# Moving scaling and summing between VectorE, ScalarE and GpSimd in the rounds of a dynamic-convolution kernel

## The chip, the cores and the metric

The kernel runs on one Trainium2 chip, on all 8 cores of it. Each core gets its own launch of the same program. The metric is the device time of the slowest core in microseconds (us). Engines are named as the profile names them: PE is TensorE, ACT is ScalarE, DVE is VectorE, POOL is GpSimd, SP is SyncE.

## The reference

The input is x, 32 images of 128 channels and 48 x 48 pixels (N = 2304). Two residual blocks follow each other:

```
x = x + L0_conv(gn(x))
x = x + L1_attention(gn(x))

gn:  groups of 4 channels;  (v - mean) / sqrt(var + 1e-5) over group and pixels
L0:  f = relu(Wc x + bc)                        32 channels
     dynW = a 3x3 kernel per channel, made from the image's mean and from its maxima in 3x3 blocks
     out = Wf (depthwise conv(f, dynW) + b_ad) + bf
L1:  q, k, v from 8 heads of 16; 64 landmarks = means of 36 consecutive tokens
     attn1, attn2, attn3 = softmaxes of q.kl, ql.kl, ql.k
     out = attn1 @ pinv(attn2) @ (attn3 @ v) + a 33-tap convolution of v;  then w_out, b_out
pinv: 6 Newton-Schulz steps, started from the transpose divided by
      max(column sums) * max(row sums), taken over ALL images and heads
```

The pseudo-inverse's starting factor is a maximum over all 32 images. So every core computes the first block and attn2 of all 32 images, and only the rest of attention is done for its own 4 images.

## The kernel before, in words

The program has three phases: the convolution phase (all 32 images, then the first projections of the core's own images), the pseudo-inverse phase, and the attention phase. The change touches the first alone.

**Rounds.** The convolution phase is a software pipeline. Each engine has a list of steps written out by hand, `one(t)` for t = -3 to 30, and `last_rounds` for t = 31. In round t several images are worked on at once: image t+3 is read for maxima (DVE `maxima`, L436), squares (ACT L656) and half sums (POOL L276); image t+2 gets its statistics and dynamic weights; image t+1 is convolved; image t gets its output projection and residual (DVE L404); image t-1 has its x1 squared (ACT L668) and summed by segments (POOL L283 and L289, then DVE L464, giving `lsum`, 64 segment sums); image t-2 has its second normalisation factor and landmarks; image t-3 has its landmark scores and their softmax. Images alternate between two or five buffers. Each engine does its list in order, and only semaphores tie the engines together.

**The chain in a round that the change touches.**

- ACT `image_mean` (L661) sums the half sums into `st`; ACT `x1_mean_` (L673) sums `lsum` into `st` and scales by 1/N, with an accumulator that is read by a second instruction.
- PE `group_stats` (L884) multiplies `st` by the group matrix. It waits for both means and for the squares. It stands between the second and third piece of `f_chunk` (L856), whose results ACT takes out in `f_out` (L683), three pieces a round.
- DVE `statistics` (L410 to L417) makes the variances; `centre` (L425, L427) the centred maxima. POOL `rstd` (L294) raises the two variances to the power -1/2.
- DVE `scale` waits for `rstd`. It writes `wcs` = the 128 x 32 weights times the factor (L443), which PE needs in `select` (L891) and in the next round's `f_chunk`, and `xl` = (lsum - gseg) * factor, 128 x 64 (L448), which PE needs in `landmarks` (L908). For the core's own images it copies the factors too (L446, L447).
- POOL waits for `wcs` and `xl` before it goes on with `x1_half_2` (L289), the second halving of the segment sums, then `image_half` (L276), `normalise` (L309), a memset in rounds 0 to 10 (L392), and in the next round `spread_keys` (L303) and `x1_half_1` (L283).
- ACT `softmax_exp` (L709) takes four exponentials of 128 x 64, each with an accumulator for its sum, so each is followed by an accumulator read. DVE `softmax_factor` (L479) takes the reciprocals of the four sums.
- DVE `tap_factors` (L454 to L459) makes the table for PE `tap_weights` (L899); every fourth round has a `column_sums` on PE (L931) and a `column_max` on DVE (L484).

ACT's order in a round is: image mean, x1 mean, three f pieces, x1 square, exponentials, y copy, image square, y copy, dynamic weights, landmarks copy. DVE's is: residual 0 and 1, statistics, centre, maxima 0, scale, score maximum (L474), residual 2 and 3, landmark sums (L464), tap factors, softmax factor, maxima 1 and 2.

Of the kernel before, what the change touches and what calls it, by code (L numbers as in the profile page):

```python
# [16 lines left out]
KK = 3  # L17
# [120 lines left out]
def phase_conv(nc, g):  # L138
# [8 lines left out]
    with ExitStack() as ph:  # L147
# [16 lines left out]
        gm2, g2, v2, r2, mhalf = (t_(n, [C, 2]) for n in ("gm2", "g2", "v2", "r2", "mhalf"))  # L164
        gseg = t_("gseg", [C, 1])
# [15 lines left out]
        st_ps, st_var, st_rstd = (s("st_" + n) for n in ("ps", "var", "rstd"))  # L181
# [81 lines left out]
        def _(pool):  # L263
# [57 lines left out]
            p.memset(mhalf[:], -0.5)  # L321
            p.memset(st[:], 0.0)
# [46 lines left out]
            def one(t):  # L369

                if t >= B - 1:
                    if t == B - 1:
                        last_rounds()
                    return
                if here(t - 3):
                    spread_keys(t - 3)
                if here(t - 1) and t - 1 < B - 1:
                    x1_half_1(t - 1)
                if here(t + 2) or here(t - 2):
                    rstd(t)  # L380
# [16 lines left out]
        def _(dve):  # L397
# [9 lines left out]
            def statistics(t):  # L407

                dve.wait_ge(st_ps, turn(t))
                v.tensor_copy(gm2[:], pS[:, 0:2])  # L410
                v.tensor_scalar(gseg[:], pS[:, 1:2], float(SEG), None, ALU.mult)
                if here(t + 2):
                    v.tensor_scalar(nfb[:], pS[:, 0:1], -1.0, None, ALU.mult)
                v.drain()
                v.scalar_tensor_tensor(g2[:], pS[:, 0:2], 1.0, gm2[:], ALU.mult, ALU.mult)
                v.drain()
                v.scalar_tensor_tensor(v2[:], pS[:, 2:4], EPS, g2[:], ALU.add, ALU.subtract).then_inc(st_var, 1)  # L417
                if here(t + 2):
                    centre(t + 2)

            def centre(n):
# [6 lines left out]
                                mean.to_broadcast([C, SLOTS_F, 2 * KK]), ALU.subtract)  # L428
# [9 lines left out]
            def scale(t):  # L438

                n, l = t + 2, t - 2  # L440
# [3 lines left out]
                if here(l):  # L444
                    if l >= FIRST:
                        v.tensor_copy(R2[:, l - FIRST:l - FIRST + 1], r2[:, 1:2]).then_inc(d_factors, 1)  # L446
                        v.tensor_scalar(NM2[:, l - FIRST:l - FIRST + 1], gm2[:, 1:2], -1.0, r2[:, 1:2], ALU.mult, ALU.mult).then_inc(d_factors, 1)  # L447
                    v.tensor_scalar(xl[:], lsum[:, l % 2, :], gseg[:], r2[:, 1:2], ALU.subtract, ALU.mult).then_inc(l_xl, 1)  # L448
# [11 lines left out]

            def landmark_sums(b):

                dve.wait_ge(x1_half, b + 1)
                v.tensor_reduce(lsum[:, b % 2, :], sum2[:], axis=AX.X, op=ALU.add).then_inc(x1_sums, 1)  # L464

            def last_sums(b):

                v.drain()
                v.tensor_reduce(lsum[:, 2, :], X1[:, b % MINE, :].rearrange("p (m s) -> p m s", s=SEG), axis=AX.X, op=ALU.add).then_inc(x1_sums, 1)

# [68 lines left out]
            def statistics_pair():  # L539
# [4 lines left out]
                v.tensor_copy(gm2[:], means)  # L544
                v.tensor_scalar(gsegp[:], means, float(SEG), None, ALU.mult)
# [5 lines left out]
            def scale_pair():  # L551
# [7 lines left out]
                v.scalar_tensor_tensor(NM2[:, first:first + 2], gm2[:], -1.0, r2[:], ALU.mult, ALU.mult)  # L559
# [11 lines left out]
            def last_rounds():  # L571
# [13 lines left out]
                scale(t)  # L585
# [25 lines left out]
            def one(t):  # L611
# [15 lines left out]
                if chain:  # L627
                    scale(t)
# [18 lines left out]
        def _(act):  # L647
# [9 lines left out]

            def image_mean(u):
# [44 lines left out]
            def softmax_exp(y):  # L703
# [58 lines left out]
            def last_rounds():  # L762
# [3 lines left out]
                x1_mean_(t - 2)  # L766
# [5 lines left out]
                x1_mean_(t)  # L772
                x1_mean_(t - 1)
# [24 lines left out]
            def one(t):  # L798
# [7 lines left out]
                if here(t - 2):  # L806
                    x1_mean_(t - 2)
# [3 lines left out]
                if here(t - 1) and t < B:  # L811
                    x1_square(t - 1)
                if here(t - 3):
# [15 lines left out]
        def _(pe):  # L829
# [1226 lines left out]
```

## Time and profile before

| what | value |
|---|---|
| median of 3 runs | 702.06 us (701.80 to 702.19) |
| the profiled execution's own time | 701.37 us |
| its span, slowest core | 699.6 us (cores 695.7 to 699.6) |
| busy: PE / weight loads | 626.8 us (90%) / 355.6 us (51%) |
| busy: DVE / ACT / POOL | 535.0 (76%) / 532.0 (76%) / 364.3 us (52%) |
| granted TensorE clock, mean | 0.991 to 0.996 |

The span runs from the first to the last instruction of a core; some 1.8 us of the device time lie outside it. Times below are microseconds from the span's start, on the slowest core (core 7). A timeline row has the start, the length, the engine, the line, the operation, the tiles, and in brackets the idle time just before it and what ended that.

### The profile page before, as it was taken

How to read it: one execution, taken by the hardware profiler on the slowest of the kernel's cores; microseconds unless marked ns; L12 is line 12 of the kernel's file. 1: busy time of each engine (PE TensorE's matmuls, PEld its weight loads, DVE VectorE, ACT ScalarE, POOL GpSimd, SP SyncE). 2: the span in 40 equal slices, each digit the busy share in tenths (PEclk: the TensorE clock that was granted, in tenths of full speed). 3: DMA queues.
4: the chain of work that ended last, by engine and by line, in shares of the span. 5: the costliest groups of instructions: out<-in, count | busy, mean ns of one | idle time of the engine just before them, and what ended most of it. 6: DMA issues, size and time to landing. Idle time of an engine off the chain costs nothing. (4 is left out here: it accounts for less than half of the span.)

```text
span 699.6 us, 18312 instructions; the slowest of 8 cores (695.7 to 699.6 us)
## 1 busy us (share of the span) xinstructions
PE 626.8 (90%) x7052; PEld 355.6 (51%) x7052; DVE 535.0 (76%) x1141; ACT 532.0 (76%) x1189; POOL 364.3 (52%) x341
## 2 busy tenths in 40 slices
PE   0899899889999999999699998999999999999996
PEld 0344444444444444445457887544654455445532
DVE  2698988888889888896595999568556855685567
ACT  3589999999999999998566997856575657565643
POOL 2489888988889888986643542032203220322002
PEclk9999999999999999999899999999999999999999
DMA  8433323362333323300000000000000000001001
GB/s 247 165 137 136 127 84 131 138 182 92 128 138 136 111 98 135 137 1 1 1 1 0 2 1 1 3 2 1 35 36 2 0 37 35 1 1 43 28 3 68
DMA packets 8086, 45.96 MB, mean 66 GB/s; under 512 B 704, under 2 KB 3008, under 8 KB 3520
## 3 DMA queue, kind: packets, MB, share of 16 engines
q1 hardware_dynamic: 8000, 44.79, 18.2%
q8 instruction: 57, 0.93, 0.6%
q14 instruction: 29, 0.24, 0.1%
HBM read 40.07 MB, written 4.72 MB: 64 GB/s over the span
## 5 line engine op out<-in xcount | busy, mean ns | idle before, releaser
L869 PE MATMUL PS<-c_FP,c_Wd 128*64 128x288 f32 x768 | 106.5, 411 | 0.7 <-ACT c_FP L683 0.7
L404 DVE SCALAR_TENSOR_TENSOR X<-PS,c_bias_o,XV 128x576 f32<-128x576 f32 x128 | 98.2, 803 | 2.2 <-PE PS L838 2.2
L276 POOL TENSOR_TENSOR c_hx<-XV 128x1152 f32<-128x1152 f32 x32 | 86.4, 2700 | 2.3 <-DVE c_wcs L443 2.0
L436 DVE TENSOR_REDUCE c_raw<-XV 128x3 f32<-128x768 f32 x96 | 86.9, 930 | 0.0
L1524 DVE TENSOR_REDUCE M<-PS 128x8 bf16<-128x512 f32 x72 | 46.4, 686 | 47.7 <-PE PS L1783 47.7
L856 PE MATMUL PS<-XV,c_wcs 128*32 128x384 f32 (+1 forms) x768 | 78.3, 498 | 1.2 <-ACT c_FP L683 0.5
L283 POOL TENSOR_TENSOR c_sum<-X 128x1152 f32<-128x1152 f32 x31 | 71.0, 2289 | 4.9 <-issue 4.6
L656 ACT ACTIVATE junk<-XV 128x2304 bf16<-128x2304 f32 x32 | 68.9, 2152 | 1.7 <-DMA XV<-in_x 1.4
L869 PEld LDWEIGHTS PS<-c_FP,c_Wd 128*64 128x64 f32 x768 | 51.4, 135 | 34.7 <-ACT c_FP L683 3.4
L683 ACT ACTIVATE c_FP<-PS,c_fb 128x384 f32<-128x384 f32 x96 | 53.7, 609 | 17.5 <-PE PS L856 17.4
L1476 POOL TENSOR_TENSOR X<-X,Z 128x384 f32<-128x384 f32 x23 | 23.0, 1000 | 82.5 <-ACT Z L1689 82.5
L668 ACT ACTIVATE junk<-X 128x2304 bf16<-128x2304 f32 x31 | 65.5, 2114 | 0.0
L1559 DVE RECIPROCAL rec<-PS 128x384 f32<-128x384 f32 x23 | 58.7, 2554 | 8.4 <-PE PS L1854 8.4
L1649 ACT ACTIVATE E<-PS 128x768 f32<-128x768 f32 x48 | 38.9, 823 | 34.2 <-PE PS L1828 34.2
L838 PE MATMUL PS<-c_Y,c_T 32*128 32x288 f32 x512 | 55.5, 447 | 0.0
L289 POOL TENSOR_TENSOR c_sum<-c_sum 128x576 f32<-128x576 f32 x31 | 40.7, 1312 | 25.4 <-DVE c_xl L448 24.8
L1641 ACT ACTIVATE E<-PS 128x1024 f32<-128x1024 f32 x36 | 36.9, 1025 | 14.9 <-PE PS L1762 14.8
L1349 POOL COPY VH<-XV 32x408 f32<-32x408 f32 (+1 forms) x24 | 11.9, 495 | 64.7 <-ACT XV L1671 63.2
L1173 POOL TENSOR_SCALAR V<-Q 128x512 f32<-128x512 f32 x24 | 20.4, 849 | 41.0 <-DVE Q L1215 22.3
L661 ACT ACTIVATE c_junkm<-c_hx 128x1152 bf16<-128x1152 f32 x32 | 38.9, 1214 | 0.7 <-POOL c_hx L276 0.7
L709 ACT ACTIVATE c_ex<-PS,c_nmx 128x64 f32<-128x64 f32 x120 | 35.9, 313 | 1.3 <-DVE c_nmx L474 1.1
L838 PEld LDWEIGHTS PS<-c_Y,c_T 32*128 32x128 f32 x512 | 26.4, 183 | 19.3 <-issue 19.2
(232 smaller groups left out, 1495.7 us busy)
## 6 DMA issues: line engine op xcount, KB each, us to landing
XV<-in_x SPq DMA_DIRECT2D x32, 1152.0 KB, 6.2
out<-X SPq DMA_DIRECT2D x3, 1152.0 KB, 4.2
out<-X SPq DMA_DIRECT2D x1, 768.0 KB, 3.4
c_T<-in_tables SPq DMA_DIRECT2D x1, 609.5 KB, 11.4
TM<-in_skew SPq DMA_DIRECT2D x1, 512.0 KB, 9.1
TNP<-in_skew SPq DMA_DIRECT2D x1, 384.0 KB, 11.6
out<-X SPq DMA_DIRECT2D x2, 192.0 KB, 1.9
K<-in_consts SPq DMA_DIRECT2D x1, 377.0 KB, 8.8
```

The lines of the kernel that those rows point to most:

```text
L276: p.tensor_tensor(hx[:], X[:, u % XRING, 0:N // 2], X[:, u % XRING, N // 2:N], ALU.add).then_inc(x_half, 1)
L283: p.tensor_tensor(sum1[:], seg[:, :, 0:SEG // 2], seg[:, :, SEG // 2:SEG], ALU.add)
L404: v.scalar_tensor_tensor(out_rows(X1[:, b % MINE, :], half, par), PS[:, O_BANK + par:O_BANK + par + 3:2, 0:YCOLS].rearrange("p h (i w) -> ...
L436: v.tensor_reduce(raw2[:, n % 2, KK * k:KK * (k + 1)], part, axis=AX.XY, op=ALU.max)
L656: a.activation(junk[:, int(u == 1)], src, ACT.Square, scale=N ** -0.5, accum_out=st[:, u % 2, 2:3])
L668: a.activation(sink, src, ACT.Square, scale=N ** -0.5, accum_out=st[:, b % 2, 3:4]).then_inc(x1_squared, 1)
L683: a.activation(FP[:, per * c:per * (c + 1), 1:WW + 1], PS[:, f_bank(c), F_COLS[c]].rearrange("p (i w) -> p i w", w=WW), ACT.Relu, bias=fb[ ...
L838: last = mm(PS[:, O_BANK + q, 0:YCOLS], wfz[rows, q, :], Y[rows, b % 2, YCOLS * half:YCOLS * (half + 1)], start=True, stop=True)
L856: last = mm(dst[:, WW * (first - per * c):WW * (last_ - per * c)], wcs[:, m % 2, :], rows[:, r0:r0 + 2 * (last_ - first) - 1:2, :], start= ...
L869: last = mm(PS[64 * h:64 * (h + 1), Y_BANK + half, Y_COLS], Wd[:, m % 2, 64 * dx:64 * (dx + 1)], FP[:, i0:i0 + 2 * per - 1:2, dx:dx + WW], ...
L1524: v.tensor_reduce(bass.AP(groups.tensor, groups.offset, [list(groups.ap[0]), [ROWS, PAIRS], [1, 2]]), PS[:, AUX[bank], :].rearrange("p (g ...
L1559: v.reciprocal(rec[:], PS[:, DEN_BANK, 0:CW]).then_inc(den_free, 1)
```

## The change

Sums and scales change engines, and POOL drops two waits:

- The sum of the 64 segment sums (was ACT `x1_mean_`, Copy with scale 1/N and accumulator) becomes a DVE `tensor_reduce` in `total`, behind a drain, right after `landmark_sums` or `last_sums`. The factor 1/N moves into `per_n` and into constants of `statistics`, `own_factors` and `statistics_pair`.
- The sums of the exponentials (was the accumulator of ACT's four activations) become one DVE `tensor_reduce` of 128 x 4 x 64 in `softmax_factor`, with a drain behind it. The pair of last images keeps its accumulators.
- `wcs` and `xl` are now written by ACT (`factors`), as Copy with a per-partition scale, right after `x1_square`. DVE centres the landmarks first (`lcen`, in `statistics`), and no longer makes `gseg` but in the last round. For t = 31 DVE still scales `xl` (`last_scale`).
- POOL no longer waits for `wcs` and `xl` after `rstd`. PE's `select` waits for `n_centred` as well.

```diff
@@ POOL one(t)
                 if here(t + 2) or here(t - 2):
                     rstd(t)
-                if here(t + 2):
-                    wait(n_xs, t + 3)
-                if here(t - 2):
-                    wait(l_xl, t - 1)
@@ DVE statistics(t)
-                v.tensor_copy(gm2[:], pS[:, 0:2])
-                v.tensor_scalar(gseg[:], pS[:, 1:2], float(SEG), None, ALU.mult)
+                v.tensor_tensor(gm2[:], pS[:, 0:2], per_n[:], ALU.mult)
+                if t == B - 1:
+                    v.tensor_scalar(gseg[:], pS[:, 1:2], float(SEG) / N, None, ALU.mult)
...
+                if here(t - 2) and t < B - 1:
+                    v.scalar_tensor_tensor(lcen[:], pS[:, 1:2].to_broadcast([C, LM]), -float(SEG) / N, lsum[:, t % 2, :], ALU.mult, ALU.add).then_inc(l_cen, 1)
@@ DVE scale(t) becomes own_factors(t): nothing but R2 and NM2 of the core's own images
-                dve.wait_ge(st_rstd, turn(t))
-                if here(n):
-                    v.tensor_scalar(wcs[:, n % 2, :], wc4[:, 0:CM], r2[:, 0:1], None, ALU.mult).then_inc(n_xs, 1)
...
-                    v.tensor_scalar(xl[:], lsum[:, l % 2, :], gseg[:], r2[:, 1:2], ALU.subtract, ALU.mult).then_inc(l_xl, 1)
@@ DVE
+            def total(b, slot):
+
+                v.drain()
+                v.tensor_reduce(st[:, b % 2, 1:2], lsum[:, slot, :], axis=AX.X, op=ALU.add).then_inc(x1_mean, 1)
...
                 dve.wait_ge(l_exp, y + 1)
+                v.tensor_reduce(SM[:, y, :], ex[:], axis=AX.X, op=ALU.add)
+                v.drain()
                 v.reciprocal(RC[:, y, :], SM[:, y, :]).then_inc(l_rc, 1)
@@ ACT
+            def factors(t):
+
+                act.wait_ge(st_rstd, turn(t))
+                if here(t + 2):
+                    a.activation(wcs[:, t % 2, :], wc4[:, 0:CM], ACT.Copy, scale=r2[:, 0:1]).then_inc(n_xs, 1)
+                if here(t - 2):
+                    act.wait_ge(l_cen, t - 1)
+                    a.activation(xl[:], lcen[:], ACT.Copy, scale=r2[:, 1:2]).then_inc(l_xl, 1)
...
-            def x1_mean_(b):
-
-                act.wait_ge(x1_sums, b + 1)
-                a.activation(junkl[:, b % 2], lsum[:, 2 if b == B - 1 else b % 2, :], ACT.Copy, scale=1.0 / N, accum_out=st[:, b % 2, 1:2]).then_inc(x1_mean, 1)
@@ ACT softmax_exp(y)
-                    last = a.activation(ex[:, p, :], pL[:, 256 + LM * p:256 + LM * (p + 1)], ACT.Exp, bias=nmx[:, p:p + 1],
-                                        accum_out=SM[:, y, p:p + 1])
+                    last = a.activation(ex[:, p, :], pL[:, 256 + LM * p:256 + LM * (p + 1)], ACT.Exp, bias=nmx[:, p:p + 1])
@@ ACT one(t)
-                if here(t - 2):
-                    x1_mean_(t - 2)
...
                     x1_square(t - 1)
+                if here(t + 2) or here(t - 2):
+                    factors(t)
@@ PE select(n)
                 pe.wait_ge(n_xs, n + 1)
+                pe.wait_ge(n_centred, n + 1)
```

## Rows read from the trace of the kernel before

**Rows 1.** ACT's timeline: starts of the image mean, images 5, 7, 15, 31.
```profile
55.75 1.18 ACT L661 ACTIVATE c_junkm<-c_hx 128x1152 bf16<-128x1152 f32 x1
...
75.28 1.23 ACT L661 ACTIVATE c_junkm<-c_hx 128x1152 bf16<-128x1152 f32 x1
...
155.46 1.23 ACT L661 ACTIVATE c_junkm<-c_hx 128x1152 bf16<-128x1152 f32 x1
...
312.13 1.23 ACT L661 ACTIVATE c_junkm<-c_hx 128x1152 bf16<-128x1152 f32 x1
```

**Rows 2.** ACT's timeline, one round from image mean to image mean.
```profile
204.40 1.22 ACT L661 ACTIVATE c_junkm<-c_hx 128x1152 bf16<-128x1152 f32 x1
...
205.56 0.30 ACT L673 ACTIVATE c_junkl<-c_lsum 128x64 f32<-128x64 f32 x1
...
205.79 1.10 ACT L683 ACTIVATE c_FP<-PS,c_fb 128x384 f32<-128x384 f32 x2
207.39 0.58 ACT L683 ACTIVATE c_FP<-PS,c_fb 128x384 f32<-128x384 f32 x1 [0.50 <-PE PS L856]
...
209.98 0.30 ACT L709 ACTIVATE c_ex<-PS,c_nmx 128x64 f32<-128x64 f32 x1
210.18 0.20 ACT L709 ACTIVATION_READ_ACCUMULATOR c_ex<-PS,c_nmx 128x1 f32 x1
210.27 0.31 ACT L709 ACTIVATE c_ex<-PS,c_nmx 128x64 f32<-128x64 f32 x1
...
214.04 0.30 ACT L701 COPY c_qk<-PS 128x128 f32<-128x128 f32 x1
214.19 1.22 ACT L661 ACTIVATE c_junkm<-c_hx 128x1152 bf16<-128x1152 f32 x1
```

**Rows 3.** Waits, 50 to 390 us: who waited for whom; total, times, longest.
```profile
POOL c_sum L289 <- DVE c_xl L448: 24.8, 29, 1.1
DVE c_wcs L443 <- POOL c_r L294: 20.0, 27, 1.5
...
PE PS L884 <- ACT c_junkl L673: 11.8, 25, 0.6
```

**Rows 4.** DVE's timeline, statistics of three successive rounds, and scale.
```profile
206.51 0.16 DVE L410 COPY c_gm<-PS 128x2 f32<-128x2 f32 x1
...
206.65 0.15 DVE L413 TENSOR_SCALAR c_nfb<-PS 128x1 f32<-128x1 f32 x1
206.88 0.16 DVE L415 SCALAR_TENSOR_TENSOR c_g<-PS,c_gm 128x2 f32<-128x2 f32 x1
...
208.92 0.24 DVE L443 TENSOR_SCALAR c_wcs<-c_T,c_r 128x32 f32<-128x32 f32 x1 [0.60 <-POOL c_r L294]
...
209.30 0.42 DVE L474 TENSOR_REDUCE c_nmx<-PS 128x4 f32<-128x256 f32 x1
209.63 1.53 DVE L404 SCALAR_TENSOR_TENSOR X<-PS,c_bias_o,XV 128x576 f32<-128x576 f32 x2
...
226.08 0.16 DVE L410 COPY c_gm<-PS 128x2 f32<-128x2 f32 x1 [0.26 <-PE PS L884]
```

**Rows 5.** POOL's timeline in a round with a memset.
```profile
125.49 0.77 POOL L392 MEMSET VH<- 128x816 f32 x1
...
131.23 1.31 POOL L289 TENSOR_TENSOR c_sum<-c_sum 128x576 f32<-128x576 f32 x1 [0.84 <-DVE c_xl L448]
```

**Rows 6.** Groups by line of ACT: count, busy us, mean ns, idle before.
```profile
L1251 ACT COPY CQ<-PS 128x512 f32<-128x512 f32 x24 | 14.1, 586 | 2.1 <-PE PS L1282 1.6
L1244 ACT ACTIVATE AD<-PS,INV 128x512 f32<-128x512 f32 x4 | 2.8, 689 | 2.2 <-PE PS L1282 2.2
```

**Rows 7.** PE's timeline: select in the round of rows 2, and column sums.
```profile
210.00 0.38 PE L891 MATMUL PS<-c_wcs,c_XS 128*18 128x32 f32 x7
...
214.49 0.66 PE L931 MATMUL PS<-XALL,K 128*32 128x256 f32 x8
```

**Rows 8.** DVE's timeline, a drain beside POOL's work.
```profile
128.33 0.16 DVE L417 SCALAR_TENSOR_TENSOR c_v<-PS,c_g 128x2 f32<-128x2 f32 x1 [0.45 <-issue]
```

More of the change, by code:

```diff
@@ L163, in phase_conv @@
         st = t_("st", [C, 2, 4])
-        gm2, g2, v2, r2, mhalf = (t_(n, [C, 2]) for n in ("gm2", "g2", "v2", "r2", "mhalf"))
-        gseg = t_("gseg", [C, 1])
+        gm2, g2, v2, r2, mhalf, per_n = (t_(n, [C, 2]) for n in ("gm2", "g2", "v2", "r2", "mhalf", "per_n"))
+        gseg, lcen = t_("gseg", [C, 1]), t_("lcen", [C, LM])
         raw2 = t_("raw2", [C, 2, TAPS])
@@ L180, in phase_conv @@
         x_half, x_mean, x1_half, x1_sums, x1_mean, x1_squared = (s(n) for n in ("x_half", "x_mean", "x1_half", "x1_sums", "x1_mean", "x1_squared"))
-        st_ps, st_var, st_rstd = (s("st_" + n) for n in ("ps", "var", "rstd"))
+        st_ps, st_var, st_rstd, n_centred, l_cen = (s("st_" + n) for n in ("ps", "var", "rstd", "centred", "land"))
         n_xs, n_sel, n_t, n_wps, n_w = (s("n_" + n) for n in ("xs", "sel", "t", "wps", "w"))
@@ L321, in _ @@
             p.memset(mhalf[:], -0.5)
+            p.memset(per_n[:, 0:1], 1.0)
+            p.memset(per_n[:, 1:2], float(N) ** -2)
             p.memset(st[:], 0.0)
@@ L427, in centre @@
                 v.tensor_tensor(XS[:, :, 2 * KK:4 * KK], st[:, n % 2, 0:1].unsqueeze(2).to_broadcast([C, SLOTS_F, 2 * KK]),
-                                mean.to_broadcast([C, SLOTS_F, 2 * KK]), ALU.subtract)
+                                mean.to_broadcast([C, SLOTS_F, 2 * KK]), ALU.subtract).then_inc(n_centred, 1)
             def maxima(n, k):
@@ L436, in maxima, with own_factors, last_scale @@
                 v.tensor_reduce(raw2[:, n % 2, KK * k:KK * (k + 1)], part, axis=AX.XY, op=ALU.max)
-            def scale(t):
-                n, l = t + 2, t - 2
-                dve.wait_ge(st_rstd, turn(t))
-                if here(n):
-                    v.tensor_scalar(wcs[:, n % 2, :], wc4[:, 0:CM], r2[:, 0:1], None, ALU.mult).then_inc(n_xs, 1)
[L444 to L447, printed above, removed]
-                    v.tensor_scalar(xl[:], lsum[:, l % 2, :], gseg[:], r2[:, 1:2], ALU.subtract, ALU.mult).then_inc(l_xl, 1)
+            def own_factors(t):
+                l = t - 2
+                if FIRST <= l:
+                    dve.wait_ge(st_rstd, turn(t))
+                    v.tensor_copy(R2[:, l - FIRST:l - FIRST + 1], r2[:, 1:2]).then_inc(d_factors, 1)
+                    v.tensor_scalar(NM2[:, l - FIRST:l - FIRST + 1], gm2[:, 1:2], -float(N), r2[:, 1:2], ALU.mult, ALU.mult).then_inc(d_factors, 1)
+            def last_scale(t):
+                own_factors(t)
+                v.tensor_scalar(xl[:], lsum[:, t % 2, :], gseg[:], r2[:, 1:2], ALU.subtract, ALU.mult).then_inc(l_xl, 1)
             def tap_factors(n):
@@ L464, in landmark_sums @@
                 v.tensor_reduce(lsum[:, b % 2, :], sum2[:], axis=AX.X, op=ALU.add).then_inc(x1_sums, 1)
+                total(b, b % 2)
             def last_sums(b):
@@ L469, in last_sums @@
                 v.tensor_reduce(lsum[:, 2, :], X1[:, b % MINE, :].rearrange("p (m s) -> p m s", s=SEG), axis=AX.X, op=ALU.add).then_inc(x1_sums, 1)
+                total(b, 2)
             def score_max(l):
@@ L543, in statistics_pair @@
                 means, squares = (pS[:, 0:8].rearrange("p (i k) -> p i k", k=4)[:, :, k] for k in (1, 3))
-                v.tensor_copy(gm2[:], means)
-                v.tensor_scalar(gsegp[:], means, float(SEG), None, ALU.mult)
+                v.tensor_scalar(gm2[:], means, float(N) ** -2, None, ALU.mult)
+                v.tensor_scalar(gsegp[:], means, float(SEG) / N, None, ALU.mult)
                 v.drain()
@@ L558, in scale_pair @@
                 v.tensor_copy(R2[:, first:first + 2], r2[:])
-                v.scalar_tensor_tensor(NM2[:, first:first + 2], gm2[:], -1.0, r2[:], ALU.mult, ALU.mult)
+                v.scalar_tensor_tensor(NM2[:, first:first + 2], gm2[:], -float(N), r2[:], ALU.mult, ALU.mult)
             def score_max_pair():
@@ L584, in last_rounds @@
                 score_max(t - 3)
-                scale(t)
+                last_scale(t)
                 statistics_pair()
@@ L627, in one @@
                 if chain:
-                    scale(t)
+                    own_factors(t)
                 if here(t - 3):
@@ L771, in last_rounds @@
                 x1_square(t)
-                x1_mean_(t)
-                x1_mean_(t - 1)
                 norm(2)
@@ L805, in one @@
                     image_mean(t + 2)
-                if here(t - 2):
-                    x1_mean_(t - 2)
                 if here(t + 1):
```

## The prediction

> **What bounds the kernel now.** I first read the page, then the start of one ACT instruction per round over the whole convolution phase. The image mean of image 5 starts at 55.75, that of image 31 at 312.13 [rows 1]: 26 rounds in 256.4 us, 9.86 each. The phases behind these rounds are not touched, so the question is what one round costs. Two kinds of round must be kept apart. Between images 7 and 15 a round takes (155.46 - 75.28) / 8 = 10.02 us; the round of rows 2 takes 214.19 - 204.40 = 9.79, and nearly all the later ones do.
>
> Second view: ACT's timeline of one round [rows 2]. In 9.79 us ACT has one idle stretch, 0.50 before the third f piece. That piece comes from PE, whose group statistics stand before it and wait for ACT's own x1 mean, 0.47 each time on average (11.8 in 25) [rows 3]. So the loop is closed through ACT: image mean, x1 mean, statistics on PE, third piece, then everything else of ACT without a gap. ACT is the bound of the ordinary round. PE is not, since it waits there.
>
> Third view: the waits [rows 3] and DVE's timeline [rows 4]. DVE waits for POOL's power before it scales, 0.74 a round (20.0 in 27), and POOL then waits for that scaling, 0.86 a round (24.8 in 29). In an ordinary round both are slack. Where POOL has a memset of 0.77 as well [rows 5], POOL has no other idle time of that size than the 0.84, and its loop sets the round: this is the 10.02.
>
> **ACT, step by step.** *x1 mean out:* from 205.56 to the next instruction at 205.79 [rows 2], -0.23. The statistics on PE are released as much earlier, so the third piece is too, and the 0.50 of idle time stays. *Exponentials:* with its accumulator read one takes 210.27 - 209.98 = 0.29, of which the read's own step is 0.09. Without reads the step lies between 0.20 (the distance to the read now) and 0.16 (a duration of 0.31 less the 0.15 by which L701, which has no read behind it, is overlapped by the next: 0.30 long, next start 0.15 later) [rows 2]. I take 0.18: four times 0.11 is -0.44; bounds -0.36 and -0.52. *Two scales in:* nothing in this phase shows them. The nearest small step without a pointer operand is 0.14 to 0.15; a scale pointer adds 689 - 586 = 103 ns at 512 columns [rows 6]. For 32 columns I take 0.19, for 64 columns 0.22, together +0.41; bounds 0.34, and 0.57 if the pointer makes these instructions overlap by only the 0.10 or so that an exponential shows now (0.30 long, next start 0.20 later), since then 0.27 and 0.30 are left of 0.37 and 0.40. Their waits cost nothing: POOL's power ends by 208.92 [rows 4], and ACT comes to them at 209.98. Sum -0.23 - 0.44 + 0.41 = -0.26, so ACT's round is 9.53.
>
> Against this stands the Trainium skill, "ScalarE: Activation LUTs", section "What ACT_TABLE_LOAD costs": an activation takes about 186 ns plus 0.833 ns a column, each pointer operand adds about 93 ns, and neighbours overlap by about 93 ns. By that, an estimate, an exponential without its read still steps by 0.24 and the two scales cost 0.45, so the sum is -0.23 - 0.20 + 0.45 = +0.02 and ACT gains nothing. The trace agrees on the pointer's 0.10 [rows 6], and not on the overlap behind a plain copy, 0.15 [rows 2].
>
> **PE.** The weights used to be ready long before select, which starts at 210.00 [rows 7]. Now ACT starts to write them at 209.98 (before, relative to its image mean, 5.58; after, 0.24 earlier, 5.34), and they are there some 0.3 later, 5.65. PE, released 0.24 earlier too, would reach select at 5.36. So it waits 0.3 there, and comes out of it about where it was, with a round that is 0.26 shorter: its slack before the statistics (0.47) drops to about 0.2. In the rounds with column sums PE has up to 0.66 more to do [rows 7], in part overlapped with its neighbours; beyond the 0.2 of slack that leaves an overrun between 0 and 0.4. I take 0.13, near the low end as matmuls of different pieces overlap here, one round in four: +0.03 on average. Round: 9.56. The new wait for the centring costs nothing, since centring ends before POOL's power starts.
>
> **DVE.** Two rounds from 206.51 to 226.08 take 19.57 [rows 4]; less waits of 0.60, as much in the second round, and 0.26, 18.11 is work, with one column maximum in it. That is a reduction of 256 columns like L474, 0.33 (209.30 to 209.63). With one in four rounds the mean is 8.97. Out: wcs and xl, 0.38 (209.30 - 208.92), and gseg, 0.07 (half of 206.65 - 206.51). In: the exponentials' sum, 256 columns, 0.33, with a drain of 0.16 (206.88 - 206.65 = 0.23 with a drain, 0.07 without); the total of 64 columns, 0.14 by the same slope, and a drain, 0.16 to 0.17; the centring of 64 columns with one PSUM operand, 0.15 (between 0.07 and 0.19, half of the two scales). Sum +0.50: 9.47 of work a round. The wait for POOL goes, so it fits, but under 9.56 there are only 0.09 left; DVE is the next bound, and is late first at the score maximum and residual 2 and 3. Tap factors move earlier on the whole, as the wait goes ahead of them, so PE's wait for them falls away.
>
> **POOL.** Without the 0.84 its loop in memset rounds is at most 10.2 - 0.84 = 9.4, under 9.56, so those rounds fall to the general round. In ordinary rounds an earlier half sum is worth nothing, as ACT takes it at the round's end. DVE gives up the two-operand scalings that ran while POOL was held off, so I price contention between them at zero; it is a rival below.
>
> **Ends.** In the three short rounds before image 5 ACT has two new scales and no exponentials to gain on: +0.3. In the last rounds DVE gets two totals (2 x 0.31) on the chain to the last pair's statistics: +0.6; the round before no longer waits for POOL on DVE: -0.3.
>
> **The sum.** 26 x 9.56 = 248.6 against 256.4: -7.8; +0.3 + 0.6 - 0.3 = +0.6; in all -7.2. The profiled execution's own time, 701.37, becomes 694.2. The median of the runs stands 0.7 above it, so 694.9.
>
> **Rivals.** *A, the forecast:* ACT's round near 9.56; with the bounds of its terms 9.48 (there DVE's floor stops it) to 9.65, 692.2 to 697.5. *B, ACT gains nothing:* pointer instructions overlap by only 0.10 and the scales cost 0.57, the exponentials step by 0.20: -0.23 - 0.36 + 0.57 = -0.02, with the column sums 9.80; only the memset rounds gain. 26 x 9.80 = 254.8, -1.6 + 0.6: 701.1, no change. For it: the distance from exponential to read. Against: the 0.15 behind plain copies. The figures of the Trainium skill's section above give about this too. *C, DVE becomes the bound:* 0.2 more than summed, through waits between engines that now all have little slack, 9.70: 252.2, -4.2 + 0.6: 698.5. For it: 0.09 of slack. Against: its waits on PE are short. *D, slower:* the drains. One drain beside POOL's work cost 0.37 more than usual: 0.45 of idle time before L417 [rows 8], where the drain of rows 4 leaves 0.08 (206.88 less the end of L413 at 206.80). The two new drains lie where POOL halves the image and the segment sums, now without being held off. Were both to pay it, DVE would have 9.47 + 0.74 = 10.21: 265.5, +9.1 + 0.6, 711.8. It decides from 0.39 a round on, where DVE passes 9.86. Against: the row is one in 27 rounds.
>
> **Numbers.** A 0.57, C 0.18, B 0.15, D 0.10. The range reaches from just under A's lower end, as DVE's new terms may be dear by 0.05 a round, to 700.5, between C and B: 690.9 to 700.5 leaves out D, most of B, and little else. A measurement can tell 0.2%, 1.4 us, from no change: faster means under 700.7. A, C and a part of B (0.03) are faster, 0.78; the rest of B 0.12; D 0.10.
>
> **What would show it.** Right: image means of the ordinary round 9.5 to 9.6 apart, rounds of images 7 to 15 the same; no accumulator reads behind the exponentials, which start 0.16 to 0.20 apart; the two scales 0.3 to 0.5 together; PE idle about 0.3 before select; DVE with no wait for POOL and busy without gaps; POOL idle at its power or later, no longer before L289. Wrong: exponentials 0.24 or more apart, or scales of 0.57 (B); ACT idle in front of the statistics' third piece for more than 0.6, or before the exponentials, with DVE never idle (C); gaps of 0.4 at DVE's drains (D).

## The result, and the profile after

The changed kernel takes 699.60 us (median of 6 runs, 698.64 to 700.29); the kernel before takes 701.99 (6 runs, 701.54 to 702.52). The ratio is 0.9966, with a 95% interval of 0.9956 to 0.9977. In some executions the cores of one die run at a lower clock and the time is some per cent longer; every ratio here leaves those executions out, while a median can hold some, so the ratio is what to compare. The change gives 2.4 us, where 7.2 were forecast: a small gain, clear of the scatter, inside the range and a third of the forecast. The profiled execution took 699.41, its span is 697.2 on core 6 (cores 692.0 to 697.2).

**The rounds.** Starts of the image mean in ACT's timeline of core 6, the same four images as in [rows 1]:

```profile
56.88 1.18 ACT L681 ACTIVATE c_junkm<-c_hx 128x1152 bf16<-128x1152 f32 x1
...
76.08 1.23 ACT L681 ACTIVATE c_junkm<-c_hx 128x1152 bf16<-128x1152 f32 x1
...
153.07 1.23 ACT L681 ACTIVATE c_junkm<-c_hx 128x1152 bf16<-128x1152 f32 x1
...
307.05 1.22 ACT L681 ACTIVATE c_junkm<-c_hx 128x1152 bf16<-128x1152 f32 x1
```

26 rounds take 250.2 us, 9.62 each, and the eight rounds with a memset take 9.62 as well (76.99 / 8). On the slowest core of before they took 256.4. So the rounds give 6.2 of the 7.8 that were forecast, and 3.8 of these 6.2 are lost elsewhere.

ACT's timeline of one round (compare [rows 2]):

```profile
203.95 0.58 ACT L698 ACTIVATE c_FP<-PS,c_fb 128x384 f32<-128x384 f32 x1 [0.50 <-PE PS L867]
...
206.53 0.31 ACT L673 ACTIVATE c_wcs<-c_T,c_r 128x32 f32<-128x32 f32 x1
206.75 0.34 ACT L676 ACTIVATE c_xl<-c_lcen,c_r 128x64 f32<-128x64 f32 x1
206.99 0.91 ACT L724 ACTIVATE c_ex<-PS,c_nmx 128x64 f32<-128x64 f32 x4
207.77 0.41 ACT L706 COPY c_Y<-PS 128x288 f32<-128x288 f32 x1
```

The two scales take 0.22 and 0.24 of the engine's time (206.75 - 206.53, 206.99 - 206.75), together 0.46 where 0.41 was forecast. The four exponentials take 207.77 - 206.99 = 0.78, 0.195 each where 0.18 was. ACT still has one idle stretch of 0.50 and no other, so it is still the bound.

The waits between 50 and 390 us (total, times, longest), and PE's row for the select of this round:

```profile
POOL XALL L309 <- DVE RC L490: 15.8, 30, 2.8
...
PE PS L903 <- ACT c_wcs L673: 7.1, 25, 0.6
...
PE PS L867 <- ACT c_FP L698: 5.7, 26, 0.2
```

```profile
206.90 0.38 PE L903 MATMUL PS<-c_wcs,c_XS 128*18 128x32 f32 x7 [0.27 <-ACT c_wcs L673]
```

PE now waits 0.27 for the weights (forecast 0.3). The old wait of its statistics (11.8 in 25, [rows 3]) has fallen to 3.3 in 17, now for the image mean; behind it PE waits 0.2 for one of ACT's f pieces before its own third piece, and ACT's 0.50 of idle time stays. POOL waits for the reciprocals, and no longer for a scaling; the old first two rows of [rows 3] are gone.

DVE's timeline in the same round: the centring, the total behind the landmark sums, and the exponentials' sum with its drain:

```profile
203.87 0.22 DVE L418 SCALAR_TENSOR_TENSOR c_lcen<-PS,c_lsum 128x64 f32<-128x64 f32 x1
204.00 0.17 DVE L426 TENSOR_TENSOR c_XS<-c_raw,PS 128x18 f32<-128x18 f32 x1
...
207.17 0.75 DVE L471 TENSOR_REDUCE c_lsum<-c_sum 128x64 f32<-128x576 f32 x1
208.01 0.22 DVE L466 TENSOR_REDUCE c_st<-c_lsum 128x1 f32<-128x64 f32 x1
208.15 0.15 DVE L456 TENSOR_TENSOR c_fb<-PS,c_T 128x1 f32<-128x1 f32 x1
...
209.36 0.40 DVE L488 TENSOR_REDUCE SM<-c_ex 128x4 f32<-128x256 f32 x1
209.83 0.18 DVE L490 RECIPROCAL RC<-SM 128x4 f32<-128x4 f32 x1
```

The centring steps by 0.13 (forecast 0.15), the total by 0.14 (0.14), and the drain ahead of it leaves 0.09 of idle time, not the 0.45 of [rows 8]. From the exponentials' sum to the reciprocal are 0.47, for 0.33 and 0.16 forecast.

**Behind the rounds.** The views are PE's row of the last pair's statistics, and windows of core 6 (window, its length, busy us of PE, PEld, DVE, ACT and POOL with counts, granted clock, DMA share, GB/s):

```profile
333.56 0.30 PE L1028 MATMUL PS<-c_st,K 128*32 128x8 f32 x8 [3.80 <-DVE c_st L466]
```

```profile
334.00:338.00 4.00, 3.73 (x12) 2.83 (x13) 2.78 (x15) 0.93 (x4) 0.69 (x1) 0.50 0.00 0
338.00:342.00 4.00, 2.66 (x9) 1.89 (x9) 0.12 (x1) 1.95 (x6) 3.41 (x6) 0.50 0.01 2
...
434.00:438.00 4.00, 2.83 (x35) 1.33 (x29) 1.59 (x3) 2.57 (x5) 0.26 (x1) 0.65 0.00 0
438.00:442.00 4.00, 3.67 (x86) 2.75 (x86) 2.12 (x4) 2.43 (x4) 0.00 (x0) 0.50 0.02 4
```

The same view of the kernel before, core 7:

```profile
339.00:343.00 4.00, 3.56 (x20) 2.89 (x21) 2.12 (x13) 1.71 (x9) 0.69 (x1) 0.57 0.00 0
343.00:346.00 3.00, 1.31 (x9) 0.99 (x8) 0.26 (x2) 1.91 (x5) 2.56 (x3) 1.00 0.01 3
346.00:350.00 4.00, 4.00 (x20) 2.29 (x19) 1.25 (x2) 1.51 (x4) 3.00 (x8) 0.57 0.00 0
...
438.00:442.00 4.00, 2.96 (x80) 1.77 (x76) 2.58 (x4) 3.10 (x5) 0.00 (x0) 1.00 0.01 2
...
670.00:674.00 4.00, 3.97 (x28) 1.08 (x28) 0.99 (x1) 1.56 (x3) 0.00 (x0) 0.58 0.00 0
```

A clock of 0.50 is the lower of TensorE's two levels, 1.2 GHz of 2.4; a mean between 0.50 and 1.00 is a window with a part of it at the lower level. In both kernels PE idles for 3.8 us before the last pair's statistics, and is then at the lower level for a while: in the kernel before for two stretches of some 3.4 us, in the changed one for one of 13.6. And in the changed kernel there is a stretch of 6.8 us at the start of the attention phase, where the kernel before has none on any core. With windows of 1 us on every core, the low stretches behind the rounds come to 13.6 or 13.7 us on six cores of the changed kernel (10.2 and 6.8 on the other two), and to 6.8 on six of before (10.2 and 3.4 on the other two). That at 432 to 442 us stands on cores 1, 2, 4, 6 and 7 of the changed kernel. Near the end of the attention phase it is the other way about: six cores of the kernel before have a low stretch of 3.4 us at 669 to 674 (the last window above), and one core of the changed kernel has one.

The Trainium skill, "TensorE: Matmul & The Clock Gate", section "HAM oscillation — how this bites in real kernels", describes such a thing: PE waits, its clock drops, and the next burst of matmuls starts slow. The trace agrees, with a clock of 0.50 behind the gap of 3.80.

**Where the time went.** Mean over the eight cores of the profiled execution, by marks in the timelines, in us. The mark of the last pair's statistics is the DVE instruction that first reads them (`gsegp`), 1.3 us behind PE's row above; that of the attention is the first cast on ACT.

| stretch | before | after | difference |
|---|---|---|---|
| start to image mean 5 | 54.7 | 55.2 | +0.5 |
| 26 rounds | 256.3 | 250.3 | -6.0 |
| image mean 31 to last pair's statistics | 27.6 | 27.8 | +0.3 |
| to the first pseudo-inverse instruction of ACT | 36.0 | 36.8 | +0.8 |
| pseudo-inverse, to the first attention instruction | 61.5 | 61.5 | 0.0 |
| attention | 262.0 | 262.7 | +0.7 |
| span, mean of the cores | 698.0 | 694.3 | -3.7 |

On the slowest core the gap is wider than in the mean: over all runs the slowest core stands 2.0 above the mean of its eight in the kernel before (71 runs beside the experiments), and 2.7 in the changed one (6 runs). Outside the span there are 1.8 us before and 2.2 after.

From image mean 2 to image mean 5, ahead of the 26 rounds, every core of the kernel before takes 25.0 and every core of the changed one 25.7. What precedes image mean 2 scatters between the cores, by 1.7 us in the kernel before and 3.6 in the changed one.

The attention phase of the changed kernel takes 261.2 on the two cores with no low stretch in it, 262.1 on the one with 3.4 us near its end, and 263.3 to 263.6 on the five with 6.8 at its start. The same holds in eleven profiled executions, of both kernels and of experiments 1, 2, 3 and 6 to 11 below: 261.0 to 261.7 on 31 cores with no low stretch, 261.7 to 263.1 on 31 with 3.4 us near the end, 263.3 to 264.0 on 17 with 6.8 at the start (the other nine have 6.8 near the end or two stretches of 3.4, and 263.0 to 264.1). So the clock costs the changed kernel some 1.6 us of its attention phase in the mean of the cores and the kernel before some 0.9, and the difference is the 0.7 of the table. The stretch behind the rounds takes 35.7 and 35.9 on the cores with 6.8 and 10.2 us of low clock, and 37.0 to 37.2 on those with 13.6.

All runs list each core's mean clock with its span, so the two kernels can be compared at the same clock (mean span of so many core runs):

| mean clock of the core | before | after |
|---|---|---|
| 0.983 to 0.985 | 700.4 (18) | 696.0 (28) |
| 0.986 to 0.988 | 699.5 (35) | 693.5 (10) |
| 0.990 to 0.992 | 698.5 (446) | 692.5 (7) |
| 0.993 to 0.995 | 696.8 (4) | 691.1 (3) |

(Before has 64 more at 0.996 and above, 695.7.) Row by row the change gives 4.4, 6.0, 6.0 and 5.7 us. But before is at 0.988 or lower in 53 of 568 core runs, and the changed kernel in 38 of 48. The lists are of different length and the small ones are rough, but they point where the profile does. They do not say why the changed kernel is at the lower clock more often.

### The profile page after: what moved, and what is told of

Its sections match the earlier page's. It is cut to its first block and busy times, and to the rows that moved or that the text cites. A ratio compares the mean times of both kernels' runs of the same rounds, so it can differ in the third digit from the quotient of the medians.

```text
span 697.2 us, 18190 instructions; the slowest of 8 cores (692.0 to 697.2 us)
## 1 busy us (share of the span) xinstructions
PE 625.9 (90%) x7020; PEld 358.6 (51%) x7052; DVE 544.7 (78%) x1138; ACT 526.3 (75%) x1066; POOL 363.3 (52%) x343
## 5 line engine op out<-in xcount | busy, mean ns | idle before, releaser
L880 PE MATMUL PS<-c_FP,c_Wd 128*64 128x288 f32 x768 | 108.2, 416 | 0.7 <-ACT c_FP L698 0.7
L276 POOL TENSOR_TENSOR c_hx<-XV 128x1152 f32<-128x1152 f32 x32 | 84.4, 2638 | 0.3 <-issue 0.3
L849 PE MATMUL PS<-c_Y,c_T 32*128 32x288 f32 x512 | 57.6, 446 | 0.4 <-DVE X L402 0.2
L849 PEld LDWEIGHTS PS<-c_Y,c_T 32*128 32x128 f32 x512 | 28.6, 183 | 19.8 <-issue 19.7
L867 PEld LDWEIGHTS PS<-XV,c_wcs 128*32 128x32 f32 x768 | 22.6, 110 | 29.1 <-issue 14.2
```

Of the source, the lines that this page charges most:

```text
L276: p.tensor_tensor(hx[:], X[:, u % XRING, 0:N // 2], X[:, u % XRING, N // 2:N], ALU.add).then_inc(x_half, 1)
L849: last = mm(PS[:, O_BANK + q, 0:YCOLS], wfz[rows, q, :], Y[rows, b % 2, YCOLS * half:YCOLS * (half + 1)], start=True, stop=True)
L867: last = mm(dst[:, WW * (first - per * c):WW * (last_ - per * c)], wcs[:, m % 2, :], rows[:, r0:r0 + 2 * (last_ - first) - 1:2, :], start= ...
L880: last = mm(PS[64 * h:64 * (h + 1), Y_BANK + half, Y_COLS], Wd[:, m % 2, 64 * dx:64 * (dx + 1)], FP[:, i0:i0 + 2 * per - 1:2, dx:dx + WW], ...
```

## The experiments

Ratios are to the kernel before, run on the same chip, with 95% intervals.

**1 and 2. Is it the gap?** Extra matmuls on constants into a PSUM bank that is free at that point shorten PE's idle time before the last pair's statistics, in the changed kernel and in the kernel before. Nothing reads their results.

```diff
                 scores(t - 3)
+                pe.wait_ge(resid, OGR * B)
+                for _ in range(4):
+                    mm(PS[:, 3, 0:CW], g["ident"], T[:, 0:CW], start=True, stop=True)
                 group_stats_pair()
```

> The changed kernel, with four extra matmuls of 384 columns on TensorE (result unused) in its 3.8 us wait before the statistics of the last pair. Theory (clock): the rounds did become shorter by 0.23 each, 6 us, and 3.8 us of it were given back because TensorE's granted clock stays at the low level for 13.7 us behind that wait (6.8 in the kernel before) and for 6.8 us more at the start of attention. With the wait filled, the first stretch disappears or shrinks and the pair statistics to first pseudo-inverse instruction falls from 37.1 to 35 us or less; total 1 to 3 us under the changed kernel, 696.5 to 698.5. Rival (work order): the give-back is DVE's new sums on the chain of the last pair, the clock is only a symptom; then the time is that of the changed kernel, 699.6, or worse by the added matmuls.

> The kernel before with the same four matmuls in the same wait. Theory (clock): it had two low stretches of 3.4 us there, so it gains at most half of what the changed kernel gains, 0.5 to 1.5 us: 700.5 to 701.5. Rival (work order): no difference, 702.0.

Changed kernel with the fill: 699.59 (0.9959, 0.9948 to 0.9970). Before with the fill: 701.94 (0.9988, 0.9973 to 1.0002). PE's row of the last pair's statistics in the first, core 2, shows 1.02 of idle time left:

```profile
331.50 0.25 PE L1028 MATMUL PS<-c_st,K 128*32 128x8 f32 x8 [1.02 <-DVE c_st L466]
```

The low stretch that followed shrank from 13.6 to 3.4 us on six cores, the time to the pseudo-inverse from 36.8 to 35.8 on average, and six of eight spans are 691.2 to 693.0. The mean of the cores over all runs fell by 0.9 (694.65 to 693.72). But the time did not move, as it goes by the slowest core, and I had expected 696.5 to 698.5: here core 3, late from the start (image mean 5 at 57.4), with 6.8 us of low clock behind the rounds and an attention phase of 264.0. That filling the gap takes the low stretch behind it away, or most of it, is shown by the clock. In the kernel before the low stretches behind the rounds went on seven cores, the time to the pseudo-inverse from 36.0 to 34.2, and the mean of the cores from 698.3 to 696.8. That is 1.5 us, more than the 0.9 of the changed kernel, where I had expected at most half of it; and three of its cores now have a low stretch of 3.4 at 437 to 441. By the ratios, which go by the slowest core, neither kernel moved by more than the intervals allow.

**3. Is the start late because ACT scales there?** DVE scales the weights in rounds -2 to 0 (`early_scale` waits for the power and scales, on DVE). In the kernel before POOL waits for that scaling; here it does not.

```diff
+                if t <= 0 and chain:
+                    early_scale(t)
...
-                if here(t + 2) or here(t - 2):
+                if t > 0 and (here(t + 2) or here(t - 2)):
                     factors(t)
```

> The changed kernel, but in rounds -2 to 0 DVE scales the weights, as before, instead of ACT. Theory (clock): in the changed kernel two cores ran the matmuls at 25 to 28 us at half pace and came to image 2 at 31.2 to 31.9 instead of 28.2 to 29.8 us, so the slowest core lost about 1 us; with earlier weights no core is later than 30 us there, total 698.5 to 699.3. Rival (chance): the late cores of the start are scatter that has nothing to do with where the weights are scaled; same spread of 28 to 32 us, total 699.6.

702.21 (1.0002, 0.9992 to 1.0012). The gain that I had expected did not come: the start became later on all cores, image mean 5 at 58.5 to 59.9 on six. DVE's row and POOL's, core 0:

```profile
17.12 2.55 DVE L442 TENSOR_SCALAR c_wcs<-c_T,c_r 128x32 f32<-128x32 f32 x1
```

```profile
17.03 2.61 POOL L276 TENSOR_TENSOR c_hx<-XV 128x1152 f32<-128x1152 f32 x1
```

The scaling of 128 x 32, 0.24 in [rows 4], takes 2.55 and ends at 19.67, when POOL's halving ends (19.64). So what the run shows is the cost of a scaling without POOL's wait; whether ACT's scaling delays the start it leaves open. The Trainium skill, "SBUF — State Buffer", section "Who interferes with whom", states this as a lock: VectorE and GpSimd share one pair of ports, and of two instructions that need it the second to start is blocked until the first has finished. The trace agrees to 0.03 us.

**4. What did POOL's two waits do in the kernel before?** Only they are taken out; the scalings stay on DVE.

```diff
                     rstd(t)
-                if here(t + 2):
-                    wait(n_xs, t + 3)
-                if here(t - 2):
-                    wait(l_xl, t - 1)
```

> The kernel before, and only POOL's two waits behind the power taken out. My account: only the eight rounds with a memset, 10.02 us each, gain; they fall to 9.79, and the others stay: 26 rounds in 254.6 instead of 256.4, total 700.2. Rival (contention): DVE's scalings of the weights and landmarks now run while POOL halves, wait for it or hold it up, and each round gets longer by 0.2 or more: 26 rounds in 260 or more, total 705 or more.

729.75 (1.0387, 1.0368 to 1.0407), 28 us slower; my account missed and contention held: a round takes 10.6 us. DVE's and POOL's rows, core 2:

```profile
203.20 0.24 DVE L439 TENSOR_SCALAR c_wcs<-c_T,c_r 128x32 f32<-128x32 f32 x1 [0.60 <-POOL c_r L294]
203.35 1.33 DVE L444 TENSOR_SCALAR c_xl<-c_lsum,c_gseg,c_r 128x64 f32<-128x64 f32 x1
```

```profile
203.33 1.30 POOL L289 TENSOR_TENSOR c_sum<-c_sum 128x576 f32<-128x576 f32 x1 [0.16 <-issue]
```

`xl` takes 0.31 in the kernel before and is held here for the whole of POOL's halving, 1.31 to 1.34 in all 23 rounds between 56 and 300 us. So the two waits were a guard for DVE's scalings, not slack. In the changed kernel nothing of DVE is held like that: `lcen` runs beside POOL's first halving in 0.22, and each of DVE's instructions takes the same time in all its rounds on core 6, to 0.05 us.

**5. And if the waits stay while ACT scales?** The changed kernel with POOL's two waits put back (the reverse of the diff above).

> The changed kernel with GpSimd's two waits put back: it waits for ScalarE's scaling of weights and landmarks, which ends at 207.1 in the round where L289 now starts at 205.8. Theory: GpSimd's loop gets 1.3 us longer than its 8.7 of work and becomes 10.0 or so in every round, with the memset rounds at 10.5: 26 rounds in 260 to 264, total 709 to 714. Rival (GpSimd has slack, the removed waits bring nothing outside the memset rounds): 9.62 in the ordinary round, total 700 to 703.

737.32 (1.0504, 1.0491 to 1.0518): again far beyond what I expected. POOL's, DVE's and ACT's rows in a round of core 3:

```profile
207.34 1.30 POOL L289 TENSOR_TENSOR c_sum<-c_sum 128x576 f32<-128x576 f32 x1 [1.75 <-ACT c_xl L680]
```

```profile
208.68 0.75 DVE L475 TENSOR_REDUCE c_lsum<-c_sum 128x64 f32<-128x576 f32 x1 [1.30 <-POOL c_sum L289]
...
211.40 0.33 ACT L715 ACTIVATE c_Wd<-PS 128x192 f32<-128x192 f32 x1 [0.90 <-PE PS L915]
```

The wait goes round: ACT's `xl` is late in its list, POOL's halving waits for it, DVE's landmark sums for POOL, the tap factors stand behind those, PE's tap weights wait for them, and ACT for PE. This round is 10.6 us and the mean of the 26 is 10.9, and PE's idle times in it let its clock drop inside the rounds as well (mean clock 0.970 to 0.977). So the two edits belong together: either alone costs 4 to 5%.

**6 and 7. The two sums, one at a time.** The changed kernel with the exponentials' sums back in ACT's accumulators, and with the segment total back on ACT (`x1_mean_`, a Copy with accumulator behind the image mean).

```diff
                     last = a.activation(ex[:, p, :], pL[...], ACT.Exp, bias=nmx[:, p:p + 1],
+                                        accum_out=SM[:, y, p:p + 1])
...
-                v.tensor_reduce(SM[:, y, :], ex[:], axis=AX.X, op=ALU.add)
-                v.drain()
```

```diff
+                    x1_mean_(t - 2)
...
-                total(b, b % 2)
```

> The changed kernel with the sums of the exponentials back in ScalarE's accumulators and VectorE's reduction gone. Theory (ScalarE bounds the round at 9.62; an exponential steps by 0.195 without its read and 0.29 with it): each round is 0.38 longer, 10.0, 26 rounds in 260 instead of 250, total 708 to 710. Rival (VectorE bounds the round): it is relieved of 0.5 a round, so the round gets shorter or stays at 9.62, total 699 or less.

> The changed kernel with the sum of the segment sums back on ScalarE. Theory (ScalarE bounds): each round is 0.23 longer, 9.85, 26 rounds in 256, total 705 to 706. Rival (VectorE bounds): relieved of 0.31 a round, total 699 or less. Second rival (TensorE has slack only as long as the statistics come early): the third piece waits as well, 10.0 or more a round.

Accumulators: 707.78 (1.0071, 1.0057 to 1.0084), round 9.99. Segment total: 705.17 (1.0031, 1.0017 to 1.0044), round 9.86. Rows of ACT in the first:

```profile
211.60 0.30 ACT L722 ACTIVATE c_ex<-PS,c_nmx 128x64 f32<-128x64 f32 x1
211.79 0.20 ACT L722 ACTIVATION_READ_ACCUMULATOR c_ex<-PS,c_nmx 128x1 f32 x1
211.89 0.31 ACT L722 ACTIVATE c_ex<-PS,c_nmx 128x64 f32<-128x64 f32 x1
...
212.75 0.41 ACT L704 COPY c_Y<-PS 128x288 f32<-128x288 f32 x1
```

Here the exponential itself steps by 0.19 and its read by 0.10, and the four take 212.75 - 211.60 = 1.15, not 0.78. In the second the mean takes 0.24 of ACT's time. The rounds grow by just that, 0.37 and 0.24. A loop bound elsewhere would have swallowed a part of that, so ACT is the bound of the changed kernel, and DVE, relieved of a sum and a drain in either run, is not. Each sum is worth its place, and moved alone each would turn the change into a loss: with the scales on ACT, either sum left there makes the kernel slower than before.

**8 and 9. All the gaps filled.** Extra matmuls in five of PE's waits: five before the last pair's statistics, two before its landmarks and two behind them, two before the pseudo-inverse, one in the first attention step.

```diff
                 scores(t - 3)
+                pe.wait_ge(resid, OGR * B)
+                for _ in range(5):
+                    mm(PS[:, 3, 0:CW], g["ident"], T[:, 0:CW], start=True, stop=True)
                 group_stats_pair()
                 project("k", 2)
                 project("v", 2)
+                for _ in range(2):
+                    mm(PS[:, 3, 0:CW], g["ident"], T[:, 0:CW], start=True, stop=True)
                 landmarks_pair()
...
+                    if b == 0 and u == 0:
+                        mm(PS[:, 5, 0:CW], g["ident"], K[:, 0:CW], start=True, stop=True)
```

> The changed kernel with extra matmuls (result unused) in five TensorE waits: five before the last pair's statistics, two before the last pair's landmarks, two before the fourth key projection, two behind the last product of the pseudo-inverse, one behind the first scores of attention. Theory (clock): the low stretches between 330 and 345 and between 432 and 443 us fall to 3.4 us or nothing on most cores; spans of the median core 691 to 693, total 696 to 698.5 (the slowest core also hangs on the start). Rival (work order): lows shrink, but the time stays at 699.6, as the chains there are those of DVE and ACT.

> The kernel before with the same extra matmuls. Theory (clock): it has few low stretches to lose; 700 to 702, and its distance to the changed kernel with the same extra matmuls is 4 to 6 us, near the 6 of the rounds, instead of the 2.4 measured without them. Rival (work order): the distance stays 2.4.

Changed kernel: **696.72** (0.9916, 0.9902 to 0.9930), better than both kernels. Before: 700.48 (0.9955, 0.9938 to 0.9972). Windows of the first, core 2:

```profile
336.00:340.00 4.00, 3.62 (x17) 2.08 (x16) 1.84 (x9) 1.52 (x6) 1.62 (x3) 1.00 0.01 2
...
664.00:668.00 4.00, 3.56 (x28) 1.33 (x28) 0.00 (x0) 1.99 (x4) 0.00 (x0) 0.53 0.00 0
```

No core has a low stretch before 660 us, and the time to the pseudo-inverse is 34.5 on all eight (36.8 without the fill; 34.4 in the kernel before with it). Behind the rounds the two kernels are now 0.1 apart, not 0.8. But the fill helps both kernels alike: the mean of the cores over all runs goes from 698.3 to 696.2 in the kernel before and from 694.7 to 692.6 in the changed one, 2.1 each, and the change is worth 3.6 with or without it. I had expected 4 to 6 us between them with the gaps filled; the rival, that the distance stays, came out. The low level came back elsewhere: 3.4 or 6.8 us of it at 662 to 672, where the kernel before with the fill has none, and the attention phase takes 263.3 on average, not 261.3; and the start of this execution is 1.2 us later (56.0 and 54.7). By the ratios, 0.9916 and 0.9955, the change is worth 2.7 us with the fill in both. So the fill brings back what the clock took behind the rounds, and not what the change lost to it in all.

**10 and 11. Does the instant decide?** One more memset and its drain at POOL's start (the expectation says VectorE, which is a slip), in either kernel. It shifts all that follows and changes none of it.

```diff
             wait(k_loaded, 16)
+            p.drain()
+            p.memset(FP[:], 0.0)
             p.tensor_scalar(pmask...
```

> The changed kernel with one more memset (and its drain) on VectorE's start, which moves all that follows by about 1 us and changes none of the work behind the start. Theory: whether a stretch at the low clock falls behind a given gap of PE hangs on the instant at which the gap falls; in the profile of the changed kernel the cores whose image-5 mean starts at 54.0 to 54.5 and at 56.9 have a low stretch of 6.8 us at 432 to 442, those at 55.5 and 57.6 have none. So a shift moves the low stretches between cores or takes them away: the pattern differs from that of the changed kernel, and the time is 698.5 to 700.2, not simply the changed kernel's plus the shift. Rival: the low stretches belong to the work of the stage, whatever the instant: same pattern on the same cores (13.6 us behind the rounds, 6.8 us at the attention's start on five), and the time is the changed kernel's plus the shift, 700.7. Round 9.62 by both.

> The same memset and drain in the kernel before. Theory: the pattern of low stretches (3.4 and 3.4 us behind the rounds, none at the attention's start) changes on some cores, to the long stretches that the changed kernel shows, and the time is 701.5 to 704.5. Rival: same pattern, time 703.1 to 703.6 (the kernel before plus the shift of 1.1 to 1.6 us). Round 9.86 by both.

Changed kernel: 699.56 (0.9967, 0.9954 to 0.9980). Before: 702.13 (1.0005, 0.9996 to 1.0014). The shift was smaller than meant, 0.7 us of image mean 5 in the kernel before and within the cores' scatter in the changed one. The low stretches stood on other cores all the same. That alone says little: the changed kernel's own six runs put them on other cores from run to run (the mean clock of core 0 is 0.991 in one and 0.983 or 0.984 in five), and with a shift of 0.7 or less the two theories also foretell nearly the same time. Two cores of one execution of the shifted changed kernel, core 0 and then core 1, that run the same program half a microsecond apart (image mean 5 at 54.83 and 55.30):

```profile
432.00:436.00 4.00, 2.83 (x36) 1.32 (x36) 1.68 (x3) 2.57 (x5) 0.17 (x1) 0.64 0.00 0
```

```profile
432.00:436.00 4.00, 2.99 (x76) 1.74 (x75) 1.98 (x4) 3.08 (x7) 0.48 (x2) 1.00 0.00 0
```

Of the 16 cores of the two changed kernels, those with image mean 5 at 53.96 to 54.83 (eight) and at 56.88 have the low stretch at the attention's start; those at 55.06 to 55.83 (six) and at 57.57 have not. In the shifted kernel before two cores now have it, at 437 to 445, where none had it in the one profile without the shift. That speaks for the instant as what decides, and does not show it: the mark was read off afterwards, and in experiment 1 a core at 54.32 has the stretch and three at 54.66 to 54.81 have not. And in the kernel before the start of image mean 5 does not sort the cores (it is 55.09 on one with it and 55.07 on one without), so the mark is not the whole of it, and the long stretch behind the rounds stayed on seven of eight cores of the changed kernel.

## Why the prediction was right or wrong

**ACT's round: right in kind, mis-sized by 0.11.** ACT was and is the bound. -0.23 for the mean held (experiment 7: 0.24). The exponentials step by 0.195, not 0.18: -0.38 in place of -0.44, inside the bounds. The scales take 0.46, not 0.41, inside the bounds too. The sum is -0.15, not -0.26. The figures of the Trainium skill, "ScalarE: Activation LUTs", section "What ACT_TABLE_LOAD costs", which I weighed and did not take, give as an estimate 0.45 for the scales, which the trace bears out with 0.46, and 0.24 for an exponential, where it shows 0.195; the sum +0.02 was further off than mine. With a round of 9.62 for 9.56, this is 1.7 us.

**Memset rounds, PE's select, drains: right.** The memset rounds fell to the general 9.62; PE waits 0.27 for the weights; the two drains leave no gaps of 0.4 (rival D), and the exponentials' sum goes beside ACT's work. The column sums cost nothing visible (every round behind image 7 takes 9.62 or 9.63 on core 6), where 0.03 was forecast.

**DVE: no bound.** Rival C did not come. DVE is busy 54.18 of 58 us in six rounds (201 to 259 us), and its timeline shows only one idle time over 0.15 us in them, 0.29, but the round follows ACT's sum to 0.01 in experiments 6 and 7.

**POOL's waits: right about the changed kernel, wrong about the kernel before.** I priced contention at zero as DVE gives up its scalings, and that was so, for this reason. The prediction announces contention as a rival and then lists none, and it reads POOL's wait as slack in ordinary rounds; it protected DVE from a lock. Experiment 4 shows 28 us for the same edit without the move, experiment 5 some 38 us for the move without the edit (737.3 against 699.6).

**The ends: +0.6 forecast, +0.8 measured, in part by luck.** The last rounds cost +0.3, as forecast. The three short rounds before image 5 cost 0.7 on every core, where 0.3 was forecast. The mean of the start is only +0.5, since what precedes image mean 2 is 0.2 earlier. It scatters by more than that: on cores 5 and 6 of the changed kernel twelve matmuls at 25 us take 3.15 in place of 1.69, which comes in runs of the kernel before with a fill or a shift too, and makes those cores 2 to 3 us late. Without these two cores the start is where it was (54.6 and 54.7).

**A slip in the range.** Rounds of 9.48 and 9.65 give 692.8 and 697.2 by the sum of the prediction, not 692.2 and 697.5. Nothing hangs on it.

**The step that failed** is the sentence "The phases behind these rounds are not touched, so the question is what one round costs": the sum has no term for them. Their work is the same; their time is not, as TensorE's lower clock falls on them differently. The mis-sized round alone would have left a gain of 5.5. The forecast's sum ends at a median of 694.9, the measured one is 699.6, and the 4.7 us between them are, from the tables above: the round 1.7; the ends 0.2; behind the rounds 0.8 and in the attention 0.7, both TensorE's lower clock; 0.7 by which the slowest core stands further above the mean; and 0.4 outside the span. That makes 4.5. Shown by experiment is the clock's part behind the rounds: 0.8 between the kernels without the fill, 0.1 with it (8 and 9). Its part in the attention is read off the cores with and without low stretches, in eleven executions; the fill did not win it back. The slowest core's 0.7 is not traced to one cause: in the profiled execution core 6 stands 2.8 above the mean, 1.6 of it from its late start and the rest from its low stretches, and core 7 of the kernel before 1.6, with 1.0 from its start. Not explained is the 0.4: the time outside the span is 2.2 in the changed kernel and in experiments 1, 3, 6, 7 and 8, 2.0 in 4, and 1.8 in the kernel before, in 2, 5, 9, 11, and in 10, which is the changed kernel with one memset more.

**Open:** why the stretch behind the rounds is 13.6 us in one kernel and two of 3.4 in the other, behind an equal gap of 3.8. The instant at which the gap falls is a candidate, and these runs do not settle it. Filling the waits at 660 to 672 us was not tried.

## What to carry to other kernels

When a phase gets faster, look at where PE idles behind it: there a part of the gain can be handed back through TensorE's clock. A dozen extra matmuls in such waits took this kernel from 699.6 to 696.7, and they helped the old one too, by 0.45%. Compare kernels core by core at equal granted clock before you call a change small: 4 to 6 us here, against the 2.4 of the medians. But the clock is a result of the change as well, and what one keeps is the smaller figure as long as the low stretches come with it. And before you drop a wait that looks like slack, ask which two engines it keeps apart; one edit of a pair, tried alone, can cost more than ten times what both bring.

## What the runs showed of the hardware that I had not expected

- DVE's `tensor_scalar` of 32 and 64 columns took 2.55 and 1.33 us beside POOL instructions of 2.61 and 1.30, instead of 0.24 and 0.31. A sum by DVE (`L488`, 0.40) or a centring with one PSUM input (0.22) beside POOL's work was not held.
- The low clock level came and went on cores that ran the same program half a microsecond apart, and cost 2.3 us of attention (263.5 against 261.2) where it fell on the start of that phase.
- Twelve matmuls at the start took 3.15 us on two cores and 1.69 on the others.
- The device time outside the span was 2.2 us in some variants and 1.8 in others.
